# Decoder layer, cross step: small vector operations moved to ScalarE and GpSimd

## What was changed

The maximum with its constant (`smax`), both sums of variance and epsilon (`veps`) and the negated mean (a new `neg_mean`) go from VectorE to ScalarE. The shift of z becomes one product on GpSimd. GpSimd also multiplies q by w_q and adds the two halves of the depth (`weigh_q`), so that one matmul with a matrix of ones replaces the two with `wq_rows`.

```diff
 # constants, in the attention stage
-        cst["wq_rows"] = sb("wq_rows", [P, KT, P])
+        cst["eps"] = sb("eps", [P, 1])
+                    chain(pool.memset(cst["eps"][:], EPS))
-                    for k in range(KT):
-                        chain(pool.tensor_scalar(cst["wq_rows"][:, k, :], cst["ones"][:], cst["vec3"][:, 2, k:k + 1], None,
-                                                 ALU.mult))
 # load_qT (sync)
-                    after(sp, scores_done, b - 2)
+                    after(sp, wq_q_done, b - 2)
 # scores (tensor)
-                    for k in range(KT):
-                        pe.matmul(s_ps, cst["wq_rows"][:, k, :], qT[t % 2][:, k, :].unsqueeze(1).broadcast_to([P, CT, NQ]),
-                                  start=(k == 0), stop=False)
+                    after(pe, wq_q_done, t)
+                    pe.matmul(s_ps, cst["ones"][:], q_sum[:].unsqueeze(1).broadcast_to([P, CT, NQ]), start=True, stop=False)
 # scalar, after we_hi of t+1 and before the tanh of t-1
+                    if live(t):
+                        act.wait_ge(z_mean_done, t + 1)
+                        after(act, z_shift_done, t - 1)
+                        act.activation(neg_mean[:], mv[0][:, :, 0], ACT.Copy, scale=-1.0)
+                        act.activation(veps[0][:], mv[0][:, :, 1], ACT.Identity, bias=cst["eps"][:]).then_inc(z_var_done, 1)
 # scalar, after y2 of t
+                    if live(t - 3):
+                        after(act, r3_mean_done, t - 3)
+                        after(act, r3_rstd_done, t - 4)
+                        act.activation(veps[1][:], mv[1 + (t - 3) % 2][:, :, 1], ACT.Identity, bias=cst["eps"][:])\
+                            .then_inc(r3_var_done, 1)
                     if live(t + 2):
                         after(act, neg_smax_done, t + 2)
                         after(act, turned_done, t + 1)
+                        act.activation(smax[:], neg_smax[:], ACT.Identity, scale=-1.0, bias=const[:]).then_inc(smax_done, 1)
 # vector
-                    dve.tensor_scalar(smax[:], neg_smax[:], -1.0, const[:], ALU.mult, ALU.add).then_inc(smax_done, 1)
-                        dve.tensor_scalar(veps[0][:], mv[0][:, :, 1], EPS, None, ALU.add).then_inc(z_var_done, 1)
-                        dve.tensor_scalar(veps[1][:], mv[n][:, :, 1], EPS, None, ALU.add).then_inc(r3_var_done, 1)
-                        dve.scalar_tensor_tensor(shift[:], mv[0][:, :, 0], -1.0, rstd[0][:], ALU.mult, ALU.mult)\
-                            .then_inc(z_shift_done, 1)
 # gpsimd
+                def weigh_q(t):
+                    pool.wait_ge(qT_in[t % 2], 16 * (t // 2 + 1))
+                    after(pool, scores_done, t - 1)
+                    pool.tensor_tensor(q_scaled[:], qT[t % 2][:], vec3[:, 2, :].unsqueeze(2).broadcast_to([P, KT, NQ]),
+                                       ALU.mult).then_inc(q_scaled_done, 1)
+                    after(pool, q_scaled_done, t)
+                    pool.tensor_tensor(q_sum[:], q_scaled[:, 0, :], q_scaled[:, 1, :], ALU.add).then_inc(wq_q_done, 1)
                     if live(t):
                         pool.wait_ge(z_var_done, t + 1)
                         after(pool, y2_done, t - 1)
                         pool.tensor_tensor(rstd[0][:], veps[0][:], neg_half[:], ALU.pow).then_inc(z_rstd_done, 1)
+                        pool.wait_ge(z_rstd_done, t + 1)
+                        pool.tensor_tensor(shift[:], neg_mean[:], rstd[0][:], ALU.mult).then_inc(z_shift_done, 1)
                     if live(t + 1):
                         # w_lo, we_lo of t + 1
+                    if live(t + 3):
+                        weigh_q(t + 3)
                     if live(t - 3):
                         # rstd and y3 of t - 3
```

More of the change, by code:

```diff
@@ L726, in cross_and_tree @@
         g_mat = sb("g_mat", [P, KT, NQ])
+        q_scaled = sb("q_scaled", [P, KT, NQ])
+        q_sum = sb("q_sum", [P, NQ])
         c_nat = [sb(f"c_nat{u}", [P, CT, D]) for u in range(2)]
@@ L760, in cross_and_tree @@
         shift = sb("shift", [P, CT])
+        neg_mean = sb("neg_mean", [P, CT])
         sa_bank = ps("sa_ps", [P, 512])
@@ L785, in cross_and_tree @@
         z_done = [sem(f"z_done{ct}") for ct in range(CT)]
+        q_scaled_done, wq_q_done = sem("q_scaled_done"), sem("wq_q_done")
         z_stats_done, z_mean_done, z_var_done = sem("z_stats_done"), sem("z_mean_done"), sem("z_var_done")
@@ L1096, in row_max @@
                     dve.tensor_reduce(neg_smax[:], s_ps, AX.X, ALU.max, negate=True).then_inc(neg_smax_done, 1)
-                    after(dve, neg_smax_done, t)
-                    after(dve, turned_done, t - 1)
-                    dve.tensor_scalar(smax[:], neg_smax[:], -1.0, const[:], ALU.mult, ALU.add).then_inc(smax_done, 1)
                 def rest_of_y2(t):
@@ L1144, in _ @@
                         dve.wait_ge(z_stats_done, CT * (t + 1))
-                        after(dve, z_shift_done, t - 1)
+                        after(dve, z_var_done, t - 1)
                         for ct in range(CT):
@@ L1148, in _ @@
                         ins.then_inc(z_mean_done, 1)
-                        dve.wait_ge(z_mean_done, t + 1)
-                        dve.tensor_scalar(veps[0][:], mv[0][:, :, 1], EPS, None, ALU.add).then_inc(z_var_done, 1)
                     if live(t + 1):
@@ L1163, in _ @@
                         ins.then_inc(r3_mean_done, 1)
-                        after(dve, r3_mean_done, b)
-                        after(dve, r3_rstd_done, b - 1)
-                        dve.tensor_scalar(veps[1][:], mv[n][:, :, 1], EPS, None, ALU.add).then_inc(r3_var_done, 1)
                         if b == L - 1:
@@ L1173, in _ @@
                             ins.then_inc(y3_done, 1)
-                    if live(t):
-                        dve.wait_ge(z_rstd_done, t + 1)
-                        after(dve, y2_done, t - 1)
-                        dve.scalar_tensor_tensor(shift[:], mv[0][:, :, 0], -1.0, rstd[0][:], ALU.mult, ALU.mult)\
-                            .then_inc(z_shift_done, 1)
                     if live(t + 2):
@@ L1190, in _ @@
             def _(pool):
+                def weigh_q(t):
[5 more added lines that the diff above has]
+                    pool.tensor_tensor(q_sum[:], q_scaled[:, 0, :], q_scaled[:, 1, :], ALU.add).then_inc(wq_q_done, 1)
+                weigh_q(0)
                 for t in STEPS:
```

## The computation

```python
def xattn(c, q, w_cq, b_cq, w_c, b_c, w_q, b_q, W_l, b_l):
    cq = einsum('bcd,bqd,d->bcq', c, q, w_cq) + b_cq
    s = (c @ w_c + b_c)[:, :, None] + (q @ w_q + b_q)[:, None, :] + cq
    a = softmax(s, axis=2)
    c2q_att = einsum('bcq,bqd->bcd', a, q)
    b_att = softmax(max(s, axis=2), axis=1)
    q2c_att = einsum('bc,bcd->bd', b_att, c)[:, None, :]
    x = concatenate([c, c2q_att, c * c2q_att, c * q2c_att], axis=-1)
    return x @ W_l.T + b_l

x = layernorm(x + attention(x, Wq, Wkv, Wo))          # x: 32 x 256 x 256, float32
x = layernorm(x + xattn(x, ctx, ...))                 # ctx: 32 x 77 x 256
x = layernorm(x + tree(x, fWq, routers, leaves, Wout, Wout_b))
```

## The kernel as it stood

| | us |
|---|---|
| median of 3 runs | 1319.13 |
| profiled execution, its time | 1318.59 |
| its span in the profile | 1316.8 |
| TensorE busy (share of the span) | 1268.0 (96%) |
| VectorE busy | 938.0 (71%) |
| ScalarE busy | 578.3 (44%) |
| GpSimd busy | 433.8 (33%) |
| TensorE busy, 880 to 1280 us | 379.18 of 400 |
| VectorE busy, 880 to 1280 us | 341.43 of 400 |
| ScalarE busy, 880 to 1280 us | 294.43 of 400 |
| GpSimd busy, 880 to 1280 us | 270.15 of 400 |

### Profiler output for the unedited kernel

One profiled execution on the slowest core, in us unless ns is written; L12 is line 12 of the kernel. 1 busy time (PEld: TensorE's weight loads), 2 busy tenths in 40 slices (PEclk: granted clock), 3 DMA queues, 4 the chain that ended last, 5 costly groups with the idle time before them and its releaser, 6 DMA issues. The chain is left out here.

```text
span 1316.8 us, 44420 instructions
## 1 busy us (share of the span) xinstructions
PE 1268.0 (96%) x19156; PEld 1119.3 (85%) x19156; DVE 938.0 (71%) x2159; ACT 578.3 (44%) x1180; POOL 433.8 (33%) x419
## 2 busy tenths in 40 slices
PE   7899999999999999999999999996799999999995
PEld 5788888888888888888888888885799999999995
DVE  3566666666666666666666666685499999999996
ACT  3333323323233222332223323221588888888882
POOL 0121212111021110211202102110368777777785
PEclk9999999999999999999999999998799999999998
DMA  5001111110110101101011010012111222212111
GB/s 183 18 20 42 36 49 35 26 35 18 43 34 24 37 18 43 34 22 40 18 42 35 19 42 18 26 43 59 31 33 57 63 64 64 64 64 64 64 37 45
DMA packets 57513, 56.16 MB, mean 43 GB/s; under 512 B 9283, under 2 KB 51686, under 8 KB 57318
## 3 DMA queue, kind: packets, MB, share of 16 engines
q1 hardware_dynamic: 57046, 52.80, 13.5%
q10 hardware_dynamic: 272, 0.52, 0.1%
HBM read 36.51 MB, written 16.78 MB: 40 GB/s over the span
## 5 line engine op out<-in xcount | busy, mean ns | idle before, releaser
L655 POOL TENSOR_TENSOR prob<-prob,rowinv 128x512 f32<-128x512 f32 x64 | 67.3, 1052 | 477.1 <-DVE rowinv L537 477.1
L283 PE MATMUL proj_ps<-xT_hi,w_hi 128*128 128x512 f32 x512 | 208.5, 407 | 11.0 <-DVE w_lo L572 9.7
L544 DVE STREAM_TRANSPOSE probT<-prob 32x512 f32<-32x512 f32 x256 | 180.0, 703 | 40.3 <-POOL prob L655 37.7
L283 PE MATMUL proj_ps<-xT_hi,w_lo 128*128 128x512 f32 x512 | 201.1, 393 | 0.0
L283 PE MATMUL proj_ps<-xT_lo,w_hi 128*128 128x512 f32 x512 | 200.3, 391 | 0.0
L347 PE MATMUL o_ps<-wo_hi,vecT_hi 128*128 128x256 f32 x512 | 143.3, 280 | 2.8 <-DVE vecT_lo L593 2.8
L347 PE MATMUL o_ps<-wo_hi,vecT_lo 128*128 128x256 f32 x512 | 143.1, 279 | 0.0
L347 PE MATMUL o_ps<-wo_lo,vecT_hi 128*128 128x256 f32 x512 | 142.8, 279 | 0.0
L444 ACT ACTIVATE prob<-prob 128x512 f32<-128x512 f32 x64 | 40.4, 632 | 222.5 <-DVE prob L528 222.5
L523 DVE TENSOR_REDUCE rowmax<-score_ps 128x16 f32<-128x512 f32 x64 | 44.3, 692 | 110.2 <-PE score_ps L316 110.1
L283 PEld LDWEIGHTS proj_ps<-xT_hi,w_hi 128*128 128x128 f32 x512 | 96.6, 189 | 30.5 <-issue 11.8
(11 more groups left out here) (161 smaller groups left out, 3337.6 us busy)
## 6 DMA issues: line engine op xcount, KB each, us to landing
x_cols<-in_xT_dram SPq DMA_DIRECT2D x16, 512.0 KB, 4.2
x_res<-in_x_rows_dram SPq DMA_DIRECT2D x64, 128.0 KB, 2.1
y_rows<-y_nat SPq DMA_DIRECT2D x256, 32.0 KB, 1.6
c_nat<-y_rows SPq DMA_DIRECT2D x32, 256.0 KB, 2.7
out_dram<-y SPq DMA_DIRECT2D x64, 128.0 KB, 1.8
cqT<-in_ctxT_dram SPq DMA_DIRECT2D x32, 77.0 KB, 2.4
q_nat<-in_ctx_dram SPq DMA_DIRECT2D x32, 77.0 KB
qT<-in_L_attn_Wkv_dram SPq DMA_DIRECT2D x2, 512.0 KB, 8.7
```

The lines of the kernel that those rows point to most:

```text
L283: ins = pe.matmul(dst[:], w[:, j, k, cols], t[:, k, :], start=(m == 0), stop=(m == 5))
L544: ins = dve.transpose(probT[b * L:(b + 1) * L, :, (b % 2) * L:(b % 2 + 1) * L], prob[b * L:(b + 1) * L, :, :])
L655: pool.tensor_tensor(prob[:], prob[:], rowinv[:].unsqueeze(2).broadcast_to([P, NH, L]), ALU.mult).then_inc(prob_done, 1)
```

## Expected

The prediction took GpSimd to set the pace: its list of 9.25 + 1.25 + 0.95 = 11.45 us is just over the old 11.36; 0.1 us over some 29 steady steps makes 3 us, giving 1322 us, range 1313 to 1332.

## Measured

Run time went up by 1.4%.

The changed kernel takes 1337.28 us (median of 4 runs, 1337.18 to 1337.8) against 1319.68 us for the kernel before, taken beside it. The ratio is 1.0137, 95% interval 1.0122 to 1.0153: 17.6 us slower.

What follows compares the result with a forecast made beforehand.

Steps and rivals of the forecast that it cites:

- slower as the likeliest side: Whole kernel: predicted chance 0.47 of slower, against 0.28 for faster and 0.25 for same.
- the prediction's own mechanism: Steady cross step: GpSimd's longer list uses up its idle time and sets the pace; TensorE's 0.27 us turn into waiting.
- GpSimd's list grows to 11.45 us: GpSimd, steady cross step: 9.25 us of list, 1.25 of new operations and waits, 0.95 standing for ScalarE; just over the old period.
- The idle time is used up: GpSimd, steady cross step: the added work and waiting fill the 2.11 us it idled for `w4q`, so GpSimd sets the pace.
- `rstd` now waits for ScalarE: GpSimd after `we`: ScalarE must first make `we_hi`, the negated mean and `veps`, so GpSimd stands some 0.95 us.
- 0.27 us a step go from TensorE: TensorE, steady cross step: half of the four passes with `wq_rows`, which hold it for 0.53 us, go.

## Review

### Why the prediction was wrong

The prediction was 1322 us (1313 to 1332) and slower as the likeliest side. The side was right, the size was not: 17.6 us lost where 3 were forecast. The side was luck: by the prediction's own mechanism, with the list as it measured (below), GpSimd would not have set the pace.

**The main cause.** In the changed kernel a two-column multiplication on VectorE (`q`, the reference's `q2c_att`: a weighted sum times the reciprocal of its softmax denominator) begins 0.19 us after GpSimd has begun `c_lo`, the low half of the operand `c`. It does not finish before `c_lo` does: 1.12 us in place of 0.23. ScalarE's `w4q`, which scales weights by `q`, and then GpSimd's own `we`, which needs `w4q`, wait for it, so GpSimd idles 1.04 us a step. With the 1.02 us that it waits for `veps` (variance plus epsilon) from ScalarE, the step is 10.04 us of GpSimd's own list + 1.02 + 1.04 = 12.10 us. Before it was 11.37 in most steps and 11.38 on average; over 25 steps the two traces come 17.9 us apart. With `q` alone done one column at a time, all else as changed, `q` ran beside `c_lo` and the kernel took 1316.16 us. With one more sum of 0.32 us on GpSimd, which moves `c_lo` behind `q`, it took 1320.16 us.

The Trainium skill, SBUF — State Buffer, section "SBUF: two separate sides", says that VectorE in a two-port mode and GpSimd share one port pair as an exclusive lock, which the one that starts first keeps for its whole instruction. The trace agrees: `q` ends 0.02 us after `c_lo`. The Trainium skill, Vector Engine (DVE) Microarchitecture Reference, section 5.1 "Performance modes — why throughput varies by op and dtype", gives such a mode to a tensor_scalar between SBUF tiles whose outermost dimension other than one is even, and names no type for it. The runs agree: the operation on two columns waited for the one of GpSimd, 1.12 us, and the same on one column did not, 0.21 us.

**"GpSimd's list grows to 11.45 us", the wait for `veps` counted in: 0.39 us too long.** It measured 10.04 + 1.02 = 11.06 us, and the forecast list was only 0.09 us over the old step, so this miss alone would have turned the sign. The new operations were near their estimates: 0.20 for the shift (0.2), 0.45 for the product (0.5), 0.32 for the sum (0.35), and the wait 1.02 (0.95). The list came out shorter mostly because the two `y` operations of GpSimd, which write the finished rows, took 2.43 us and not 2.67. The traces show when: from 975 to 1270 us `y` took 2.67 to 2.72 us where VectorE's product `leaf` (0.42 to 0.46 us) began inside it, in 25 of 26 steps of the kernel before (in the other `leaf` took 0.64 us and `y` 2.44) and in all 25 of the run with the weighing of q back on TensorE. It took 2.43 to 2.45 us in every step of the changed kernel and of the other three runs, where `leaf` began before `y`. No run moved `leaf` alone.

**"The idle time is used up": this step failed.** The 2.11 us that GpSimd waited for `w4q` were taken as slack that any added work would fill. Half of it was no slack any more: 1.04 us a step remained, because `q`, and with it `w4q`, could not be done before GpSimd's own late `c_lo` was. Had it been used up, GpSimd's round would have been 11.06 us, under the old step of 11.37, and TensorE would have set the pace. With the weighing of q alone taken off GpSimd again, the wait for `w4q` was still 1.05 us a step, and the kernel took 1324.56 us. An early step of the changed kernel, where GpSimd has no `y` to write yet and `q` runs while it is idle, does take 11.18 us.

**"`rstd` now waits for ScalarE": right, and a needed part of the loss.** With `veps` alone back on VectorE the kernel took 1310.12 us, 27 us less than with the whole change and 8 us less than before it (ratio 0.9937, 0.9922 to 0.9951), though `q` still waited for `c_lo` there. With either stall alone the step is 11.2 to 11.3 us; with both it is 12.10.

**"0.27 us a step go from TensorE": right.** The matmuls with the weighed q start 0.26 us (1099.28 to 1099.54) before the next group, where it was 0.53. A gain showed only where GpSimd did not hold the step up: 11.18 us against 11.38 in that early step, and 11.22 against 11.37 with `veps` back on VectorE.

**What could have been read beforehand.** `smax`, a two-column operation, took 0.84 us on VectorE before the change and ended 0.03 us after an operation of GpSimd; the two `veps` took 0.38 and 0.49 us and ended in the same way. `q`, of the same form, took 0.23 us while GpSimd was idle. A kernel that moves GpSimd's operations in time must ask which such operation of VectorE they will meet next.

What stays open: what holds the step at 11.33 us with `q` by columns. TensorE waits 0.2 us a step for `y2` there, and GpSimd still 0.26 us for `w4q`; no run took away either alone.

### What to carry to other kernels

When work is added to an engine with idle time, ask what its wait hangs on: if a later start of its own operations delays the operand that it waits for, the wait does not shrink. Beside GpSimd's rows, look for short tensor_scalar operations of VectorE that end when a GpSimd operation ends; such a one is harmless only until it feeds the chain. A kernel that gets faster when work is added, as this one did, may have a collision of this kind; here changing the form of the small operation or its place against GpSimd's list took the wait away.

### What the runs showed that was not expected

- A 128x2 tensor_scalar on VectorE between SBUF tiles (`q`) took 0.23 us with GpSimd idle. Where it began inside a GpSimd operation it took 0.27 to 1.13 us, by how early it began, and ended 0.01 to 0.04 us after that operation; `smax` and both `veps` did the same. As two 128x1 operations `q` took 0.34 us, inside a GpSimd operation and outside.
- 0.2 us decide: `q` 0.19 us behind the start of `c_lo` gives a step of 12.10 us, 0.21 us before it gives 11.49, with 0.4 us more work.
- On ScalarE a 128x2 Identity with a per-partition bias took 0.28 to 0.29 us, and a Copy with only a constant scale 0.19.
